# Mixtures of experts with capacity: the last expert's rows gathered by TensorE from SBUF instead of through DRAM

### Which function is being tuned?

```python
x = x + 0.5 * _L0_ffn_ref(_layernorm(x, axis=-1), ...)   # mixture, one choice, capacity 320
x = x + _L0_attn_ref(_layernorm(x, axis=-1), ...)
x = x + 0.5 * _L0_ffn_ref(_layernorm(x, axis=-1), ...)
...
x = x + 0.5 * _L3_ffn_ref(_layernorm(x, axis=-1), ...)   # mixture, two choices, capacity 512
x = x + _L3_attn_ref(_layernorm(x, axis=-1), ...)
x = x + 0.5 * _L3_ffn_ref(_layernorm(x, axis=-1), ...)

def _L3_ffn_ref(...):
    ...
    disp = disp.at[idx_k.reshape(-1), loc_c.reshape(-1)].add(contrib)
    h = jax.nn.relu(jnp.einsum('ecd,edh->ech', disp, w1) + b1[:, None, :])
    out = jnp.einsum('ech,ehd->ecd', h, w2) + b2[:, None, :]
    gathered = out[idx_k, loc_c]
    y = jnp.einsum('tk,tkd->td', gates_k * valid, gathered)
```

### What does the change do?

In the first, the third and the last mixture (not the second) the last expert's rows are no longer stored to `returned`. VectorE compares a row of column numbers 0 to 511 with each slot's token number, which gives, for each of the four groups of 512 tokens and each tile of slots, a matrix of ones and zeros. TensorE multiplies these matrices with the last expert's rows into a bank of PSUM for each group, and VectorE adds the bank's four tiles to x with weights of their own (`last_weight`; these choices get weight zero in the other sum). The order of additions and norms on VectorE changes with it. GpSimd makes the column numbers.

```diff
+        through = E - 1 if gather else E
...
             for i in range(2):
-                sp.wait_ge(stored[i], 16 * nt * (E // 2))
+                sp.wait_ge(stored[i], 16 * nt * len(range(i, through, 2)))
...
+            def gather_rows(b):
+                if b == 0:
+                    pe.wait_ge(o_ready, E + 1 + nt)
+                pe.wait_ge(selected, nt * (b + 1))
+                for j in range(GROUP):
+                    for t, n in enumerate(sizes):
+                        mm = nc.tensor.matmul(g.bank[2 + b][:, j * D:(j + 1) * D], room_of(b, t)[0:n, j * P:(j + 1) * P],
+                                              o_sb[(E - 1) % 2][0:n, t, :], start=(t == 0), stop=(t == nt - 1))
+                mm.then_inc(gathered, 1)
+
             if follow:
+                if gather:
+                    gather_rows(0)
+                    gather_rows(1)
                 ln_transpose(g, pe, ln, 0, g.bank[2])
                 follow.project(pe, ln, o_bank)
                 for b in range(1, B):
+                    if gather and b + 1 < B:
+                        gather_rows(b + 1)
                     ln_transpose(g, pe, ln, b, g.bank[2 + b])
-            elif not last:
+            elif last:
+                for b in range(B):
+                    gather_rows(b)
...
+            def select_slots(b):
+                for t, m in enumerate(sizes):
+                    nc.vector.tensor_scalar(room_of(b, t)[0:m, :], columns[0:m, :], numbers[0:m, b, t:t + 1], None, ALU.is_equal
+                                            ).then_inc(selected, 1)
...
+                if gather and e == E - 2:
+                    number_slots()
+                    select_slots(0)
+                    select_slots(1)
+                if gather and e == E - 1:
+                    select_slots(2)
+                    select_slots(3)
...
+            def add_gathered(b):
+                v.wait_ge(added, choices * GROUP * (b + 1))
+                v.wait_ge(gathered, b + 1)
+                for j in range(GROUP):
+                    k = GROUP * b + j
+                    nc.vector.scalar_tensor_tensor(g.x[:, k, :], g.bank[2 + b][:, j * D:(j + 1) * D], last_weight[:, 0, k:k + 1],
+                                                   g.x[:, k, :], ALU.mult, ALU.add).then_inc(last_added, 1)
...
+            if gather:
+                add_rows(0)
+                for b in range(B):
+                    if last and b + 1 < B:
+                        add_rows(b + 1)
+                    add_gathered(b)
+                    if not last:
+                        v.wait_ge(last_added, GROUP * (b + 1))
+                        stats(b)
+                        if b + 1 < B:
+                            add_rows(b + 1)
+                        rows(b)
...
             for e in range(E):
-                for t, m in enumerate(sizes):
+                for t, m in enumerate(sizes if e < through else []):
                     pool.wait_ge(o_ready, e + 3 + (t if e == E - 1 else 0))
                     nc.gpsimd.indirect_dma_start(
```

More of the change, by code:

```diff
@@ L341, in gpsimd @@
             ln_rstd(g, pool, self.ln, b)
+        self.number_columns(pool)
         pool.wait_ge(self.numbered, 1)
@@ L584, in moe_capacity @@
 def moe_capacity(g, name, routing, routed, w1, b1, w2, b2, last=False, twice=False, gate=None, beside=None, prefetch=None,
-                 products=None, follow=None, lead=None, later=None):
+                 products=None, follow=None, lead=None, later=None, gather=False):
     nc = g.nc
@@ L628, in moe_capacity, with number_columns @@
         twofold = TwofoldNorm(g, sb, ln) if twice else None
+        if gather:
+            free = [w1_sb[0][:], w2_sb[0][:].rearrange("p c d -> p (c d)")]
+            for room in (h_sb[0][:].rearrange("p c t -> p (c t)"), dt_sb[0][:], d_sb[0][:].rearrange("p t d -> p (t d)")):
+                free += [room[:, T * k:T * (k + 1)] for k in range(room.shape[1] // T)]
+            own = 2 * nt + max(0, 2 * nt - len(free))
+            select, numbers, folded = sb("slot_selection", [P, own, T]), sb("slot_numbers", [P, B, nt]), sb("slots_folded", [P, 2, nt])
+            rooms = [select[:, k, :] for k in range(own)] + free
+            room_of = lambda b, t: rooms[nt * b + t]
+            last_weight = sb("last_weight", [P, choices, TILES])
+            columns_i, columns, columns_made = sb("token_columns_i", [P, T], U32), sb("token_columns", [P, T]), sem("token_columns")
+            numbered, selected, gathered = sem("slots_numbered"), sem("slots_selected"), sem("rows_gathered")
+            last_added = sem("last_added")
+        def number_columns(pool):
+            nc.gpsimd.iota(columns_i[:], pattern=[[1, T]], base=0, channel_multiplier=0).then_inc(columns_made, 1)
+            pool.wait_ge(columns_made, 1)
+            nc.gpsimd.tensor_copy(columns[:], columns_i[:]).then_inc(columns_made, 1)
+        if lead:
+            lead.number_columns = number_columns
+        through = E - 1 if gather else E
         xnt_bank = [g.bank[0], g.bank[1]]
@@ L693, in _ @@
                 for b in range(B):
-                    sp.wait_ge(added, choices * GROUP * (b + 1))
+                    sp.wait_ge(last_added, GROUP * (b + 1))
                     sp.dma_start(g.out[b * T:(b + 1) * T, :].rearrange("(i p) d -> p i d", p=P),
@@ L773, in _ @@
                 for b in range(1, B):
+                    if gather and b + 1 < B:
+                        gather_rows(b + 1)
                     ln_transpose(g, pe, ln, b, g.bank[2 + b])
-            elif not last:
+            elif last:
+                for b in range(B):
+                    gather_rows(b)
+            else:
                 ln_transpose_and_logits(g, pe, ln, range(B), lambda b: g.bank[2 + b])
@@ L858, in _, with number_slots @@
                                                  ALU.mult, ALU.mult))
+            if gather:
+                hot_last = routing.hot[:, :, :, E - 1]
+                picked = weight[:].rearrange("p (c t) -> p c t", c=choices)
+                after(nc.vector.tensor_tensor(last_weight[:], picked, hot_last, ALU.mult))
+                after(nc.vector.tensor_tensor(picked, picked, last_weight[:], ALU.subtract))
+                if choices == 2:
+                    after(nc.vector.tensor_tensor(last_weight[:, 0, :], last_weight[:, 0, :], last_weight[:, 1, :], ALU.add))
+            def number_slots():
+                token, first = d_sb[(E - 1) % 2][:, :, D], 0
+                v.wait_ge(d_loaded[(E - 1) % 2], 16 * tile_loads * (E // 2))
+                if choices == 2:
+                    nc.vector.tensor_scalar(folded[:, 0, :], token, float(TOKENS), -float(TOKENS), ALU.is_ge, ALU.mult
+                                            ).then_inc(numbered, 1)
+                    v.wait_ge(numbered, 1)
+                    nc.vector.tensor_tensor(folded[:, 1, :], token, folded[:, 0, :], ALU.add).then_inc(numbered, 1)
+                    v.wait_ge(numbered, 2)
+                    token, first = folded[:, 1, :], 2
+                for b in range(B):
+                    if rest:
+                        nc.vector.tensor_scalar(numbers[0:rest, b, full:nt], token[0:rest, full:nt], -float(T * b), None, ALU.add)
+                    nc.vector.tensor_scalar(numbers[:, b, 0:full], token[:, 0:full], -float(T * b), None, ALU.add
+                                            ).then_inc(numbered, 1)
+                v.wait_ge(numbered, first + B)
+            def select_slots(b):
+                for t, m in enumerate(sizes):
+                    nc.vector.tensor_scalar(room_of(b, t)[0:m, :], columns[0:m, :], numbers[0:m, b, t:t + 1], None, ALU.is_equal
+                                            ).then_inc(selected, 1)
             v.wait_ge(small_loaded, 32)
+            if gather:
+                v.wait_ge(columns_made, 2)
             for e in range(E):
@@ L865, in _ @@
                     v.wait_ge(stored[i], 16 * nt * (nth - 1))
[L866 to L869, removed]
+                if e < through:
+                    v.wait_ge(d_loaded[i], 16 * tile_loads * nth)
+                    if rest:
+                        nc.vector.tensor_copy(slot_token[i][0:rest, full:nt], d_sb[i][0:rest, full:nt, D])
+                    nc.vector.tensor_copy(slot_token[i][:, 0:full], d_sb[i][:, 0:full, D]).then_inc(numbers_ready, 1)
+                if gather and e == E - 2:
[5 more added lines that the diff above has]
+                    select_slots(3)
                 if e == E - 1:
@@ L891, in add_rows @@
                                                        g.x[:, j, :], ALU.mult, ALU.add).then_inc(added, 1)
-            for b in range(B + 1):
+            def add_gathered(b):
[5 more added lines that the diff above has]
+                                                   g.x[:, k, :], ALU.mult, ALU.add).then_inc(last_added, 1)
+            stats = lambda b: twofold.stats(v, b) if twice else ln_stats(g, v, ln, b)
```

(19 more changed lines are left out.)

### What does the profiler show before the change?

One profiled execution on the slowest core, in us unless ns is written; L12 is line 12 of the kernel. 1 busy time (PEld: TensorE's weight loads), 2 busy tenths in 40 slices (PEclk: granted clock), 3 DMA queues, 4 the chain that ended last, 5 costly groups with the idle time before them and its releaser, 6 DMA issues. The chain is left out here.

```text
span 1611.7 us, 25456 instructions
## 1 busy us (share of the span) xinstructions
PE 1264.2 (78%) x9409; PEld 724.5 (45%) x9409; DVE 836.4 (52%) x2167; ACT 624.3 (39%) x1286; POOL 489.3 (30%) x555
## 2 busy tenths in 40 slices
PE   3955899897887956999996977683792799999494
PEld 2543555554564533555553553442561133333273
DVE  4026656551125556667653449675115888883202
ACT  1221444442223223665553214242233377676141
POOL 5552112101330046666400000116473121212443
PEclk9985999896996987999997989686895599998797
DMA  6842422100640007555522700001433312200243
GB/s 129 177 103 70 106 71 68 38 15 11 194 143 10 1 20 216 174 171 150 173 71 38 94 6 2 1 4 43 123 104 88 98 32 70 77 28 15 82 124 112
DMA packets 152549, 131.04 MB, mean 81 GB/s; under 512 B 19393, under 2 KB 138062, under 8 KB 152432
## 3 DMA queue, kind: packets, MB, share of 16 engines
q1 hardware_dynamic: 143136, 116.15, 27.1%
q0 software_dynamic: 6656, 12.00, 2.3%
q10 hardware_dynamic: 2640, 1.36, 0.6%
HBM read 81.86 MB, written 48.37 MB: 81 GB/s over the span
## 5 line engine op out<-in xcount | busy, mean ns | idle before, releaser
L2343 DVE TENSOR_REDUCE att_maxima<-psum 128x2 f32<-128x1024 f32 (+3 forms) x384 | 355.2, 950 | 177.0 <-PE psum L1982 78.0
L2224 ACT ACTIVATE att_probs<-psum 128x512 f32<-128x512 f32 (+1 forms) x640 | 320.7, 554 | 274.8 <-PE psum L2022 114.5
L108 POOL TENSOR_TENSOR rstd<-var_eps,neg_half 128x4 f32<-128x4 f32 x44 | 45.0, 1024 | 560.3 <-DVE var_eps L99 560.3
L923 POOL DMA_INDIRECT returned<-moe_out,moe_slot_tokens x112 | 107.8, 963 | 140.6 <-DVE moe_out L880 107.1
L2002 PE MATMUL psum<-att_queries,att_keys 50*128 50x512 bf16 (+3 forms) x512 | 127.9, 360 | 28.1 <-ACT att_probs L2224 16.9
L172 PE MATMUL psum<-ident,normalised_rows 128*128 128x128 f32 x192 | 44.2, 372 | 125.5 <-DVE normalised_rows L117 86.2
L797 ACT ACTIVATE moe_hidden<-psum,moe_b 128x320 f32<-128x320 f32 (+1 forms) x128 | 77.7, 607 | 130.3 <-PE psum L726 128.7
L733 PE MATMUL psum<-moe_w,moe_hidden 128*128 128x128 f32 (+1 forms) x784 | 111.4, 289 | 0.0
L1962 PE MATMUL psum<-att_keys,att_queries 48*128 48x512 bf16 (+3 forms) x512 | 95.2, 381 | 15.0 <-DVE att_maxima L2343 12.4
L726 PE MATMUL psum<-moe_slot_columns,moe_w 128*128 128x320 f32 (+1 forms) x256 | 99.0, 531 | 2.9 <-ACT moe_slot_columns L792 2.9
L733 PEld LDWEIGHTS psum<-moe_w,moe_hidden 128*128 128x128 f32 (+1 forms) x784 | 92.1, 185 | 15.5 <-issue 8.2
(11 more groups left out here) (266 smaller groups left out, 2200.1 us busy)
## 6 DMA issues: line engine op xcount, KB each, us to landing
score_terms<-att_parts SPq DMA_DIRECT2D x44, 384.0 KB, 2.8
moe_w<-l_w SPq DMA_DIRECT2D x64, 256.0 KB
moe_back<-returned SPq DMA_DIRECT2D x24, 256.0 KB, 4.4
att_queries<-score_terms SPq DMA_DIRECT2D x64, 96.0 KB
att_keys<-score_terms SPq DMA_DIRECT2D x64, 96.0 KB
att_queries<-score_terms SPq DMA_DIRECT2D x16, 384.0 KB, 4.2
att_keys<-score_terms SPq DMA_DIRECT2D x16, 384.0 KB, 5.3
dispatched<-untaken SPq DMA_DIRECT2D x2, 2064.0 KB, 24.6
```

The source lines that it names most:

```text
L923: nc.gpsimd.indirect_dma_start(out=g.returned[0:choices * TOKENS, :], out_offset=IndirectOffsetOnAxis(ap=slot_token[e % 2][0:m, t:t + 1], ...
L2224: nc.scalar.activation(probs[:, G % 2, 2 * p + r, unit_at[u]:unit_at[u] + w], g.psum[:, cols_bank + r, 0:w], ACT.Exp).then_inc(probs_ready, 1)
L2343: ins = nc.vector.tensor_reduce(maxima[:, G % 2, t, 2 * p:2 * p + 2], g.psum[:, rows_bank(k):rows_bank(k) + 2, c0:c0 + w], axis=AX, op=ALU ...
```

### How long did it take before?

| what | value |
|---|---|
| median of 3 runs | 1607.33 us |
| profiled execution, its own time | 1613.4 us |
| its span | 1611.7 us, 25456 instructions |
| mean granted TensorE clock | 0.866 of full speed |
| TensorE matmul busy | 1264.2 us, 78% |
| VectorE busy | 836.4 us, 52% |
| ScalarE busy | 624.3 us, 39% |
| GpSimd busy | 489.3 us, 30% |

### Faster or slower?

About level: a run takes 0.49% less time than it did.

| | before | after | ratio |
|---|---|---|---|
| first timing, 10 runs each | 1608.30 us | 1601.47 us | 0.9951, 95% interval 0.9928 to 0.9974 |
| the same kernel timed again, 12 against 29 runs | 1615.57 us | 1610.86 us | 0.9974, 95% interval 0.9948 to 0.9999 |
| profiled execution, its span | 1611.7 us | 1597.0 us | |
| mean granted TensorE clock | 0.866 | 0.889 | |

The medians fell by 6.8 us and by 4.7 us. The two spans lie 14.7 us apart, twice as much as the medians of the first timing: a good part of that pair's difference is chance, and the stretches have to be compared one by one.

What follows compares the result with a forecast made beforehand. Neither TensorE nor bandwidth was taken as the bound, but a chain of waits from the last expert's rows to the next attention's first operands or the end. Savings of 3.5 + 2 + 1.5 = 7 us gave 1600 us, range 1592 to 1607.

Steps and rivals of the forecast that it cites:

- 3.5 us saved in the first mixture: End of the first mixture: GpSimd's low parts for the next attention start near 127.8 us instead of 131.30, saving 3.5 us.
- the start of the additions in the first mixture: First mixture: without the last expert's stores, the first addition could start at about 109.5 us instead of 116.06.
- VectorE's selections: VectorE builds 12 or 16 selections of 512 columns per group, mostly inside its waits for the last two experts.
- a gather of the first mixture takes 3.04 us: First mixture, TensorE: 12 matrix pairs per group take 3.04 us, as the last expert's own product of that size did.
- about 2 us saved in layer 3's first mixture: End of layer 3's first mixture: ScalarE's residual, behind the fourth gather, fourth sum and root, ends about 2 us earlier.
- 8 us gained at the first group: Layer 3's first mixture: 8 us gained at the first group, of which about 2 us remain at the end.
- 1.5 us in the last mixture: Last mixture: four gathers take 15 us, the last sum lands at 1606.5 to 1609 against 1608.9; 1.5 us saved.
- The other way, a low clock under the later gathers: Followed mixtures: idle TensorE's clock drops, later gathers take 6 to 7.6 us, about 3 us lost each, 1612 us; slower 0.10.

### Why was the prediction right in its total and wrong in its terms?

The forecast was 1600 us, from 3.5 us saved in the first mixture, 2 in layer 3's first and 1.5 in the last. The kernel took 1601.5 us (ratio 0.9951, interval 0.9928 to 0.9974). Time and direction held; the split did not. Each end was measured as a stretch from the start of the last expert's output product to attention's first matmul, or to the program's end, in eleven profiles: the two kernels, the change applied to one mixture at a time, and variants of either. The mean stretch fell in the first mixture from 38.2 us (six profiles without the gather) to 37.1 (three with it as changed), rose in layer 3's first from 43.7 to 44.5 (six and three, their ranges overlap), and fell in the last from 26.4 (five, all but one whose stores were held back) to 24.0 (five): 1.1 gained, 0.8 lost, 2.4 gained, 2.7 us in sum. Each part applied alone gave 0.9984, 1.0011 and 0.9989, together 2.6 us, each with 1 inside its interval.

**Main cause of what is shown.** The last expert's rows no longer go to DRAM and back, so the first additions start 6 us earlier in the two mixtures that an attention follows (in layer 3's at 9.3 us behind the product's start, not 15.4) and 7 us earlier in the last (7.3, not 14.3). At the program's end 2.4 us reach the time. In the followed mixtures the products and sums that replace the trip take it back: nearly all in the first, all in the other.

**Right: the start of the additions in the first mixture.** Forecast at about 6.5 us earlier, it was 6.1 us earlier. Also right: VectorE's selections (its comparisons that make the matrices of ones and zeros) fit into its waits; the last six in the first mixture took 2.45 us, and the bias additions behind them began when the product was ready.

**Wrong: a gather of the first mixture takes 3.04 us.** It took 4.26. Each of its four column blocks has two 128-row products and one of 64 rows, and interleaving the sizes costs more than a third: with the tiles as the outer loop a gather took 3.1 us, while in layer 3, where all products have 128 rows, either order took 3.7 to 3.8. The forecast had GpSimd's last step on attention's first operands start at 127.8 us, 24.4 behind the product's start, and so 3.5 us saved. It started at 25.9, 1.5 us later than that, behind the third gather and its sums. The forecast also left out that with these operands only 2 us earlier the block would end with the fourth group's copy instead, so 1.4 us were saved in that profile. Reordering the products and gathering the third group before the projection brought the stretch from 36.6 to 33.0 us. On TensorE the Trainium skill's "TensorEngine Tiling (Array Packing)", under Key Properties, says that a change of tiling mode drains the engine; the 4.26 and 3.1 us agree with a price per change, though no run here tells a drain from another cost.

**Wrong: about 2 us saved in layer 3's first mixture.** It lost 0.8 us, and alone it gave 1.0011. The forecast took 8 us gained at the first group and so 6 lost behind it. The additions started only 6.0 us earlier, in good part because the first came 6.5 us behind the last remaining store and not 5.0, for a reason that no run shows. And 7.3 us were lost behind that start: VectorE needed 31.3 us from the first addition to the fourth group's normalised rows, against 24.0 before: 4.5 us for four rounds of sums, 2.4 of waiting for the third gather, 1.2 more of waiting for GpSimd's last root (the reciprocal square root of the norm). Pieces that run slower beside GpSimd are not the loss: eight additions took 3.20 us there instead of 2.31, but 3.98 in the kernel before. The forecast put the end behind the fourth gather; that one was done 3.9 us before its sums began, and it was the third that VectorE waited for. Gathering early removed that wait and gained only 0.7 us; cutting the sums to one column as well, which leaves most of the last expert's share out, took 3.0 us more off the stretch, to 40.8. So it is VectorE's added work that sets this end. On the slow additions the Trainium skill's "SBUF — State Buffer", under SBUF: two separate sides, says that VectorE and GpSimd share a pair of ports by exclusive lock and that a VectorE operation with two SBUF inputs needs it against a GpSimd operation that reads SBUF; the 3.20 and 3.98 us beside GpSimd's work agree.

**Low: 1.5 us in the last mixture.** It was 2.4, the upper end of the forecast's own bounds for the last sum (1606.5 to 1609, against 1608.9). What makes it up is not settled. In the kernel before VectorE paused ahead of the last two bias additions while the last expert's stores were issued, so that the last addition came 3.2 us later than the product allowed, and GpSimd's last store waited 1.88 us for that addition. Holding those stores until all additions were made took the pause away, but the stores then began 2.6 us later, and the stretch was 27.1 us, no shorter. The gather removes stores and pause together, and by these rows the pause alone may be worth about 2 us.

**The other way, a low clock under the later gathers,** came in part. Behind the first two gathers of the first mixture TensorE stood for 0.9 us, made four transposes and stood for 0.8 us, and its granted clock fell to 0.50 (1.2 of 2.4 GHz) in the projection that followed (114.6 to 118.0 us); when the third gather began it was 1.00 again. In three of the six profiles with a gather in a followed mixture a later gather began at about 0.50 and ended at 1.00: one took 5.3 us instead of 4.2, and the first mixture's stretch of that profile was 38.0 us; two took 4.6 instead of 3.7. It costs about 1 us when it comes, not 3, and it did not turn the result.

**What stays open.** The first timing shows 6.8 us, its interval 4 to 12, where the three ends add up to 2.7; the second timing, 0.9974 (0.9948 to 0.9999), holds 2.7. The rest was found in no stage that the change touches. Untouched stages scatter by more than that between profiles, with the gather or without: layer 1's attention from 310.3 to 319.2 us. That makes chance the likeliest reading, not a shown one. So the forecast's total was met partly by luck: its terms came to 7 us, and the ends show 2.7.

### What carries over to other kernels?

When a round trip is removed, follow the work that replaces it to what ends the block, not to the first instruction that starts sooner: here 6, 6 and 7 us became 1.1, -0.8 and 2.4. Look first at what the wait is made of: by estimate some 2.8 of the 6 us in the first mixture were GpSimd's clears of other tiles ahead of the stores, which could be moved without any gather (not tried). An engine that is almost never idle behind the removed wait (VectorE, 29.7 us in layer 3's first mixture even with early gathers, 1.8 of them a wait) turns every added operation into time, so new sums would belong on an engine that idles there; no run here tried it. And when the whole change is smaller than the scatter of untouched stages, judge it by the stretches that it touches, in several profiles.

### What did the runs show of the hardware that was not expected?

- Float32 products of 64 and 128 rows in alternation: two gathers of 12 products each took 8.52 us; ordered by size, three took 9.28 us. With 128 rows throughout, 16 products took 3.7 to 3.8 us in either order.
- VectorE stood 1.3 and 2.6 us ahead of two bias additions, with TensorE's product long issued, in all five profiles in which GpSimd issued the last expert's indirect stores between those additions, and not when these stores were held behind them (last addition at 3.84 us behind the product's start instead of 7.1). Stores of the expert before it, issued at the same place in the changed kernel, did not hold VectorE. What in the stores holds it was not found.
- GpSimd's indirect stores took 1.28 and once 1.66 us instead of 0.97 while VectorE made selections of 128 x 512.
